# Odd keys on VectorE, two mask parts shared, six places in the order of work changed, in a fused attention and FFN kernel

## The chip, the cores and the metric

The kernel runs on one core of one Trainium2 chip. The metric is the device time of one execution in microseconds. Before the change it is 1919.49 us, the median of 3 runs (1918.47 to 1920.70). The engines are TensorE (PE in the profile; PEld is its weight load), VectorE (DVE), ScalarE (ACT), GpSimd (POOL) and SyncE (SP, which issues the DMAs).

## The reference

64 images of 3x224x224 are cut into 196 patches of 16x16, each multiplied by a 768x256 embedding, plus bias and position; 32 text rows are appended, so each image has 228 rows of 256. Then one transformer layer:

```python
h = h + attn(layernorm(h))     # 16 heads of 16, causal, softmax(q k / 4), Wo, bo
h = h + ffn(layernorm(h))      # x / rms(x), ternary weights, up 256 -> 1024, gelu, / rms, ternary, down
```

All is float32 at the boundary; the ternary weights are sign(w) where |w| is above half the mean of |w|.

## The kernel before

**Pairs and stages.** The 64 images go as 32 pairs. Step t (0 to 32, then an ending) works on four pairs at once, each in another stage: pair t is embedded, normalized and gets its queries and keys (A); pair t-1 gets its values and its score maxima by rows (B); pair t-2 gets its exponentials by columns and its weighted values, which are repacked by DMA and divided by their sums (C); pair t-3 goes through projection, FFN and result (D). A step has six rounds, k = 0 to 5. Steps 3 to 31 have all four stages.

**Scores.** The four PSUM banks of `score` are filled twice in each round. First `scores_rows(t, u, k)` computes scores of pair t-1 by rows; VectorE takes their maxima (`maxima_unit`, L1014). Then `scores_columns` computes scores of pair t-2 (of pair t-1 in rounds 4 and 5) by columns, with the maxima already taken off through the queries, and ScalarE takes the exponential of all four banks in one instruction (`exponential`, L694). After it the banks are **seeded** for the next `scores_rows`: a mask of 0 and -1e30 is copied in (`seed`, L715 on ScalarE, L1037 on VectorE), and `scores_rows` accumulates on it. `SEEDS` says which banks each engine seeds in which round: before the change ScalarE all four, but in round 1 ScalarE banks 0 and 1 and VectorE banks 2 and 3. Each seed waits for the exponential of its own round (`a["exp"]`), and the next round's `scores_rows` waits for every seed.

**Banks of the other matmuls.** Three PSUM banks (`dense`) go round by the written list `DENSE`: the entry with number n uses bank n mod 3, and `emptied` makes each entry wait until the last one in that bank has been read. So the values `v0` (entry 2) wait for `mt1` (entry 29 of the step before), whose reader is `maxima_in_queries` (L1043, semaphore `v["mq"]`); `emb0` (3) waits for `o0` (0), read by `residual` (`v["h2"]`); `o0` waits for `qk2` (27), read by `queries`; `o1` for `qk3` (28), read last by the odd keys; `xt0` (23) waits for `dn0` (20), read by `final(., ., 0)` (`v["fin"]`).

**Orders.** Each engine's queue is in order and written out by hand in its `step`. In what follows, the order of VectorE in round 0 is: `maxima_unit(t-1, 0)`, `seed(t, 0)`, `maxima_in_queries(t-2, u, 1)`, `second_moments(t-3)` (residual of both blocks, moments, `ve2`); round 1 begins with `scale_of(t-3)`, which needs GpSimd's powers of `ve2`, and then come `maxima_unit(t-1, 1)` and `seed(t, 1)`. TensorE in round 0: `scores_rows`, `projection(t-3)`, `weighted_values(t-2, 1)`, `scores_columns(t-2, 2)`, `values(t-1, 0)`, `embed(t, 0, 0, 3)`; in round 1 `scores_rows`, `embed(t, 0, 3, 6)`, `weighted_values(t-2, 2)`, `scores_columns(t-2, 3)`. ScalarE in round 1: `normalized` of pair t-3 (needs `scale_of`), `hidden_columns(t, 0)`, `unscaled`, `exponential`. GpSimd in round 0: `variance_powers(t-3)` ahead of the `causal` mask of the exponentials. The context of pair t-2 is `collect` (L977: reciprocal and product), `context_hi` (ScalarE) and `context_lo` (L986). `keys` (L1066) on VectorE writes the keys of the even heads, `odd_keys` (L746) on ScalarE those of the odd heads, from the same bank.

Of the kernel before, what the change touches and what calls it, by code (L numbers as in the profile page):

```python
# [6 lines left out]
ALU = mybir.AluOpType  # L7
ACT = mybir.ActivationFunctionType
# [15 lines left out]
T2 = 2 * S  # L24
# [5 lines left out]
ROUNDS = 6  # L30
# [10 lines left out]

SEEDS = {"act": {0: (0, 4), 1: (0, 2), 2: (0, 4), 3: (0, 4), 4: (0, 4), 5: (0, 4)}, "vector": {1: (2, 4)}}

# [31 lines left out]
def build(nc, x, txt, w_embed, b_embed, pos, wqkvo, bo, w_upT, w_downT, out):  # L75
    with ExitStack() as ctx:
# [3 lines left out]
        def sem(name):  # L80
            return ctx.enter_context(nc.semaphore(name))
# [30 lines left out]
        km = sb("km", [128, 2, 2, 2, T2], F32)  # L112
        pmask = sb("pmask", [128, 2], F32)
# [52 lines left out]

        a = {n: sem("a_" + n) for n in ["pix", "emb", "xt", "q", "v0", "exp", "raw", "km",
                                        "ct", "x2t", "gelu", "sq", "w", "xn", "xn2", "seed"]}
# [11 lines left out]
        def count(per, pair, k):  # L180


            return (min(pair, NPAIR - 1) if isinstance(pair, int) else pair) * per + k
# [14 lines left out]
        def emptied(pair, name, k):  # L198

            if pair == P and name in SPARE_BANK:  # L200
                return a["exp"], count(ROUNDS, L, ROUNDS)
            m = SEQUENCE.index((pair, name, k))
            for before, other, j in reversed(SEQUENCE[:m]):
                if DENSE.index((other, j)) % 3 == DENSE.index((name, k)) % 3:
                    if other == "qk":
                        return (a["km"], count(2, before, j // 2 + 1)) if j % 2 else (a["q"], count(4, before, j + 2))
                    return released[other], count(PER[other], before, j + 1)
            return a["w"], 1
# [9 lines left out]
        def seeded(t, k):  # L218

            return live(columns_of(t, k)[0]) and live(t if k == ROUNDS - 1 else t - 1)  # L220

        def seeds_done(who, t, k):
            return sum(1 for s in range(t + 1) for j in sorted(SEEDS[who]) if seeded(s, j) and (s, j) <= (t, k))

# [120 lines left out]
        def _(eng):  # L345
# [161 lines left out]
            def scores_rows(t, u, k):  # L507

                b, third = divmod(k, 3)
                if b == 0:  # L510
                    eng.wait_ge(a["q"], count(4, t - 1, third + 2))
                    eng.wait_ge(v["km"], count(2, t - 1, 1 if third == 0 else 2))
                    eng.wait_ge(a["km"], count(2, t - 1, 2 if third == 2 else 1))

# [55 lines left out]
            def maxima_rows(pair, b):  # L570

                eng.wait_ge(v["max"], count(ROUNDS, pair, 3 * b + 3))
                eng.wait_ge(*emptied(pair, "mt", b))
                for m in range(2):
                    for qb in range(2):
                        c0 = m * S + qb * R
                        last = nc.tensor.transpose(bank_of("mt", b)[:, c0:c0 + R], mx[:, m, qb], ident[0:R, 0:R])
                last.then_inc(pe["mt"], 1)

            def step(t, hs):  # L580
                u = hs % 2
                A, Bm, Cc, Dd = live(t), live(t - 1), live(t - 2), live(t - 3)
                for k in range(ROUNDS):
# [6 lines left out]
                    if Dd and k == 2:  # L590
                        for m in range(8):
                            up(t - 3, m)
                    if A and k == 3:
                        hidden_rows(t, 0)
                        hidden_rows(t, 1)
# [18 lines left out]
                    if Bm and k == 1:  # L614
                        values(t - 1, 1)
                    if Bm and k == 2:
                        maxima_rows(t - 1, 0)
                    if A and k == 2:
# [62 lines left out]
        def _(eng):  # L681
# [33 lines left out]
            def seed(t, k):  # L715
                if k in SEEDS["act"] and seeded(t, k):
                    pair, q = columns_of(t, k)
                    eng.wait_ge(a["exp"], count(ROUNDS, pair, q + 1))
                    act(*seed_of(t, k, SEEDS["act"][k]), ACT.Copy).then_inc(a["seed"], 1)  # L719

# [16 lines left out]
            def queries(pair, u, m):  # L737
# [4 lines left out]
                for par in range(2):  # L742
                    act(qm[:, par, u, m], bank_of("qk", 2 * m)[:, 0:T2], ACT.Copy,  # L743
                        scale=pmask[:, par:par + 1]).then_inc(a["q"], 1)

            def odd_keys(pair, u, m):  # L746

                eng.wait_ge(v["km"], count(2, pair, m + 1))
                act(km[:, u, m, 1], bank_of("qk", 2 * m + 1)[:, 0:T2], ACT.Identity,
                    bias=minus[:, 0:1], scale=pmask[:, 1:2]).then_inc(a["km"], 1)  # L750

# [49 lines left out]
            def step(t, hs):  # L801
# [3 lines left out]
                for k in range(ROUNDS):  # L805
# [8 lines left out]
                    if Dd and k == 2:  # L814
                        for m in range(8):
                            gelu(t - 3, m)
                            if 3 <= m < 7:
                                square(t - 3, m - 3)
                    if A and k == 3:
                        hidden_columns(t, 1)  # L820
                    if Dd and k == 3:
# [12 lines left out]
                    if A and k == 5:  # L834
                        if began(t - 1):
                            eng.wait_ge(pe["v"], count(2, t - 1, 2))
                        hi_part("xt", 0, aT[0], t)
                        hi_part("xt", 1, aT[0], t)
                        queries(t, u, 0)
                        odd_keys(t, u, 0)  # L840
                    exponential(*columns_of(t, k))
# [8 lines left out]
                    if Bm and k == 1:  # L850
                        value_rows(t - 1, 1 - u, 1)
                    if Dd and k == 2:
                        square(t - 3, 4)
                        square(t - 3, 5)
                    if Cc and k == 3:
                        context_hi(t - 2, 0)
                    if following and k == 3:
                        pixels_hi(t + 1, 0)
                        pixels_hi(t + 1, 1)
                    if Cc and k == 5:  # L860
                        context_hi(t - 2, 1)
                    if A and k == 5:
                        queries(t, u, 1)
                        odd_keys(t, u, 1)

# [40 lines left out]
        def _(eng):  # L906
# [130 lines left out]
            def seed(t, k):  # L1037
                if k in SEEDS["vector"] and seeded(t, k):
                    pair, q = columns_of(t, k)
                    eng.wait_ge(a["exp"], count(ROUNDS, pair, q + 1))  # L1040
                    nc.vector.tensor_copy(*seed_of(t, k, SEEDS["vector"][k])).then_inc(v["seed"], 1)

# [23 lines left out]
            def keys(pair, u, m):  # L1066
                eng.wait_ge(pe["qk"], count(4, pair, 2 * m + 2))
                if began(pair - 2):
                    eng.wait_ge(pe["st"], count(ROUNDS, pair - 2, ROUNDS))
                ts(km[:, u, m, 0], bank_of("qk", 2 * m + 1)[:, 0:T2], pmask[:, 0:1], minus[:, 1:2],  # L1070
                   ALU.mult, ALU.add).then_inc(v["km"], 1)

# [26 lines left out]
            def step(t, hs):  # L1099
                u = hs % 2  # L1100
                A, Bm, Cc, Dd = live(t), live(t - 1), live(t - 2), live(t - 3)
                for k in range(ROUNDS):
# [45 lines left out]
                    if Bm and k == 2:  # L1148
                        maxima_in_queries(t - 1, 1 - u, 0)
                    if Cc and k == 2:  # L1150
                        collect(t - 2, 0)
                    if A and k == 3:
# [8 lines left out]
                        if began(t - 1):  # L1161
                            eng.wait_ge(p["rstd1"], count(1, t - 1, 1))
                        ts(ve1[:], mv1[:, :, 1:2].rearrange("p j o -> p (j o)"), EPS, None,
                           ALU.add).then_inc(v["ve1"], 1)
                    if Cc and k == 3:
                        context_lo(t - 2, 0)
                    if Dd and k == 4:
                        mean_squares(t - 3)
                    if A and t + 1 < NPAIR and k == 4:
                        pixels_lo(t + 1, 0)  # L1170
# [247 lines left out]
```

## Time and profile before

| | |
|---|---|
| median of 3 runs | 1919.49 us |
| the profiled execution | 1917.52 us, its span 1915.8 us |
| busy share of the span | PE 90%, DVE 76%, ACT 74%, POOL 46% |
| length of a step in the steady part | 56.92 us (the first `queries` start at 869.54 and at 926.46) |
| granted clock of TensorE, mean | 0.983 |

A busy share is an average over rounds with different limits. The rows of a timeline give the start, the busy time and, in brackets, the idle time of the engine just before and what ended it.

### The profile page before, as it was taken

The page shows a single profiled execution, that of the slowest core. Times are in us where ns is not written, and L with a number is a line of the kernel's source. Part 1 is how long each engine was busy: PE and PEld are TensorE (multiplying, and loading weights), DVE is VectorE, ACT ScalarE, POOL GpSimd, SP SyncE. Part 2 cuts the span into 40 slices and gives each one's busy share as a digit, 9 for nine tenths or more (in the row PEclk, how much of TensorE's full clock was granted, in tenths as well). Part 3 has the DMA queues.
Part 4 walks back from the last instruction along what each step waited for, and adds up shares of the span by engine and source line. Part 5 has one row for each costly group of instructions (what it writes and reads, how often), then busy time and mean ns, then how long its engine had stood idle before and what let it go on. Part 6 is the DMA issues. An engine that isn't in the chain of part 4 may idle for free.

```text
span 1915.8 us, 49452 instructions
## 1 busy us (share of the span) xinstructions
PE 1733.0 (90%) x20178; PEld 1401.9 (73%) x20178; DVE 1448.5 (76%) x2530; ACT 1410.4 (74%) x1915; POOL 874.5 (46%) x713
## 2 busy tenths in 40 slices
PE   5779999999999999999999999999999999999876
PEld 4667777777777777777787777777777777777655
DVE  5667777788777788777778777778877778877745
ACT  3458777778777777887777877777877777787753
POOL 2225444455444455544455544445544445554334
PEclk8889999999999999999999999999999999999988
DMA  4111011111011111111111101111101111100010
GB/s 170 31 41 44 21 49 51 53 49 49 20 45 49 52 49 49 32 33 49 53 51 48 42 24 49 51 53 49 49 18 47 49 52 49 49 25 15 22 30 23
DMA packets 64921, 85.60 MB, mean 45 GB/s; under 512 B 14306, under 2 KB 55750, under 8 KB 64440
## 3 DMA queue, kind: packets, MB, share of 16 engines
q1 hardware_dynamic: 64696, 82.44, 14.0%
q8 instruction: 160, 2.62, 0.6%
q14 instruction: 65, 0.53, 0.1%
HBM read 45.03 MB, written 14.94 MB: 31 GB/s over the span
## 4 chain that ended last, share of the span: by engine, by line
PE 41%; DVE 22%; ACT 21%; issue 14%; DMA 1%; SPq 1%; POOL 0%; ACTq 0%; DVEq 0%; POOLq 0%
PE dense L347 23%; PE score L347 13%; ACT pr L712 12%; DVE gl L995 6%; PE pvps L347 4%; DVE rs L981 3%; ACT score L719 2%; DVE qm L1048 2%; DVE mx L1029 2%; ACT qm L743 2%; DVE mx L1027 2%; DVE mx L1025 2%; ACT sq L735 2%; ACT ct_hi L776 2%; ACT g L727 1%
## 5 line engine op out<-in xcount | busy, mean ns | idle before, releaser
L712 ACT ACTIVATE pr<-score,shift 114x1824 f32<-114x1824 f32 x190 | 338.6, 1782 | 99.2 <-PE score L347 98.9
L1286 POOL TENSOR_SCALAR_AFFINE_SELECT pr<-pr 114x1368 f32<-114x1368 f32 x190 | 244.3, 1286 | 362.7 <-ACT pr L712 362.7
L347 PE MATMUL score<-km,qm 32*114 32x228 f32 (+1 forms) x4096 | 202.1, 322 | 64.8 <-ACT score L719 44.2
L1305 POOL TENSOR_TENSOR acc<-acc,sq 128x456 f32<-128x456 f32 x190 | 238.5, 1255 | 34.1 <-ACT sq L735 11.3
L347 PE MATMUL score<-qm,km 32*114 32x114 f32 (+1 forms) x4096 | 204.2, 325 | 44.8 <-DVE mx L1029 27.4
L995 DVE TENSOR_TENSOR gl<-g 128x456 f16<-128x456 f32 x256 | 227.3, 936 | 20.1 <-ACT g L727 19.5
L347 PEld LDWEIGHTS score<-km,qm 32*114 32x114 f32 x4096 | 158.0, 173 | 107.2 <-issue 63.6
L347 PE MATMUL dense<-wdn,g 128*114 128x256 bf16 x992 | 225.3, 276 | 1.5 <-ACT g L727 1.1
L347 PEld LDWEIGHTS score<-qm,km 32*114 32x114 f32 x4096 | 157.8, 175 | 93.1 <-issue 53.0
L347 PE MATMUL dense<-wdn,gl 128*114 128x256 bf16 x992 | 221.6, 273 | 0.0
L787 ACT ACTIVATE cxraw<-pvps 128x456 f32<-128x456 f32 x128 | 69.7, 545 | 202.3 <-PE pvps L347 202.3
L719 ACT ACTIVATE score<-above 114x1368 f32<-114x1368 bf16 (+1 forms) x187 | 204.8, 1095 | 5.9
L347 PE MATMUL pvps<-pr,vp 114*32 114x228 f32 x4048 | 177.9, 317 | 0.6 <-POOL km L1286 0.4
L1025 DVE TENSOR_REDUCE mx<-score 114x4 f32<-114x912 f32 x128 | 141.0, 1101 | 32.8 <-PE score L347 32.8
L1317 POOL TENSOR_TENSOR pw<-ve,exps 114x8 f32<-114x8 f32 x32 | 53.1, 1661 | 237.9 <-DVE ve L1192 237.9
L347 PEld LDWEIGHTS pvps<-pr,vp 114*32 114x32 f32 x4048 | 111.8, 111 | 59.8 <-issue 22.8
L347 PE MATMUL dense<-pT_hi,we_hi 128*128 128x392 f32 x384 | 138.9, 362 | 10.6 <-DVE we_lo L932 10.6
L727 ACT ACTIVATE g<-dense 128x456 f32<-128x456 f32 x256 | 138.2, 552 | 13.0 <-PE dense L347 10.8
L347 PE MATMUL dense<-xT_hi,wup 128*128 128x456 f16 x512 | 141.2, 358 | 3.5 <-DVE xT_lo L975 3.5
L735 ACT ACTIVATE sq<-g 128x456 f32<-128x456 f32 x256 | 141.5, 578 | 3.2 <-POOL acc L1305 3.2
L347 PE MATMUL dense<-xT_lo,wup 128*128 128x456 f16 x512 | 141.0, 357 | 0.0
L1029 DVE TENSOR_REDUCE mx<-score 114x8 f32<-114x912 f32 x128 | 140.6, 1098 | 0.0
(147 smaller groups left out, 4232.2 us busy)
## 6 DMA issues: line engine op xcount, KB each, us to landing
xin<-x SPq DMA_DIRECT2D x64, 588.0 KB, 4.8
cxraw<-cxraw SPq DMA_DIRECT2D x512, 28.5 KB, 1.8
out<-h SPq DMA_DIRECT2D x64, 228.0 KB
rs<-cxraw SPq DMA_DIRECT2D x256, 28.5 KB, 1.8
h<-txt SPq DMA_DIRECT2D x32, 64.0 KB, 3.2
km<-wqkvo SPq DMA_DIRECT2D x1, 1024.0 KB, 10.7
h<-w_upT SPq DMA_DIRECT2D x1, 1024.0 KB, 11.4
km<-w_embed SPq DMA_DIRECT2D x1, 768.0 KB, 5.4
```

The costliest lines, as they stand in the source:

```text
L347: return nc.tensor.matmul(*args, **kw)
L712: act(probs(pair, q), score[0:R, :, 0:4 * R], ACT.Exp, bias=shift[:, 0:1], scale=float(HD) ** -0.5).then_inc(a["exp"], 1)
L719: act(*seed_of(t, k, SEEDS["act"][k]), ACT.Copy).then_inc(a["seed"], 1)
L727: act(g[:, m], bank_of("up", m)[:, 0:T2], ACT.Gelu).then_inc(a["gelu"], 1)
L735: act(sq[:, m % 4], g[:, m], ACT.Square).then_inc(a["sq"], 1)
L787: act(raw[:, k % 2].rearrange("p y s -> p (y s)"), pvps[:, 0:T2], ACT.Copy).then_inc(a["raw"], 1)
L981: nc.vector.reciprocal(rs[:, b], rs[:, b]).then_inc(v["rs"], 1)
L995: tt(gl[:, m], g[:, m], hi_view(g[:, m]), ALU.subtract).then_inc(v["gl"], 1)
L1025: nc.vector.tensor_reduce(mx[:, 1, 1, 32 - 16 * third:128:32], score[0:R, :, 0:2 * R], AX.X, ALU.max)
L1029: nc.vector.tensor_reduce(mx[:, third - 1, 0].rearrange("p (i y d) -> p i y d", i=4, y=2)[:, :, :, 0], score[0:R, :, 2 * R:4 * R].rearrang ...
L1286: nc.gpsimd.affine_select(out=blocks, in_=blocks, compare_op=ALU.is_ge, fill=0.0, base=0, pattern=[[0, 4], [0, n], [1, R]], channel_multip ...
L1305: tt(acc[:], sq[:, 0] if m == 1 else acc[:], sq[:, m % 4], ALU.add).then_inc(p["acc"], 1)
```

## The change

- The odd keys go from ScalarE (`odd_keys`, two a step) to VectorE: `keys` now writes both halves.
- The seed of round 0 is shared as that of round 1 is: ScalarE seeds banks 0 and 1, VectorE banks 2 and 3.
- Six places in the orders: on TensorE `maxima_rows(t-1, 0)` goes ahead of the columns' scores of round 2; on ScalarE `hidden_columns(t, 1)` goes from the head of round 3 to behind the seed of round 2, and the second `queries` go ahead of `context_hi(t-2, 1)`; on VectorE `collect(t-2, 0)` goes from round 2 to round 3 behind the maxima, `context_lo(t-2, 0)` from round 3 to round 4 behind `mean_squares`, and so behind the maxima of round 4 too; and with the odd keys gone from ScalarE, the exponential and seed of round 5 follow the first `queries` directly.

```diff
-SEEDS = {"act": {0: (0, 4), 1: (0, 2), 2: (0, 4), 3: (0, 4), 4: (0, 4), 5: (0, 4)}, "vector": {1: (2, 4)}}
+SEEDS = {"act": {0: [(0, 2)], 1: [(0, 2)], 2: [(0, 4)], 3: [(0, 4)], 4: [(0, 4)], 5: [(0, 4)]},
+         "vector": {0: [(2, 4)], 1: [(2, 4)]}}
...
-                        return (a["km"], count(2, before, j // 2 + 1)) if j % 2 else (a["q"], count(4, before, j + 2))
+                        return (v["km"], count(4, before, j + 1)) if j % 2 else (a["q"], count(4, before, j + 2))
...
-                    eng.wait_ge(v["km"], count(2, t - 1, 1 if third == 0 else 2))
-                    eng.wait_ge(a["km"], count(2, t - 1, 2 if third == 2 else 1))
+                    eng.wait_ge(v["km"], count(4, t - 1, third + 2))
...
+                    if Bm and k == 2:
+                        maxima_rows(t - 1, 0)
                     if A and k == 3:
                         hidden_rows(t, 0)
                         hidden_rows(t, 1)
...
-                    if Bm and k == 2:
-                        maxima_rows(t - 1, 0)
...
-            def odd_keys(pair, u, m):
-
-                eng.wait_ge(v["km"], count(2, pair, m + 1))
-                act(km[:, u, m, 1], bank_of("qk", 2 * m + 1)[:, 0:T2], ACT.Identity,
-                    bias=minus[:, 0:1], scale=pmask[:, 1:2]).then_inc(a["km"], 1)
...
-                    if A and k == 3:
-                        hidden_columns(t, 1)
...
                         queries(t, u, 0)
-                        odd_keys(t, u, 0)
                     exponential(*columns_of(t, k))
                     seed(t, k)
...
+                    if A and k == 2:
+                        hidden_columns(t, 1)
                     if Dd and k == 2:
                         square(t - 3, 4)
                         square(t - 3, 5)
...
+                    if A and k == 5:
+                        queries(t, u, 1)
                     if Cc and k == 5:
                         context_hi(t - 2, 1)
-                    if A and k == 5:
-                        queries(t, u, 1)
-                        odd_keys(t, u, 1)
...
-                    eng.wait_ge(a["exp"], count(ROUNDS, pair, q + 1))
-                    nc.vector.tensor_copy(*seed_of(t, k, SEEDS["vector"][k])).then_inc(v["seed"], 1)
+                    for banks in SEEDS["vector"][k]:
+                        eng.wait_ge(a["exp"], count(ROUNDS, pair, q + 1))
+                        nc.vector.tensor_copy(*seed_of(t, k, banks)).then_inc(v["seed"], 1)
...
-                ts(km[:, u, m, 0], bank_of("qk", 2 * m + 1)[:, 0:T2], pmask[:, 0:1], minus[:, 1:2],
-                   ALU.mult, ALU.add).then_inc(v["km"], 1)
+                for par in range(2):
+                    ts(km[:, u, m, par], bank_of("qk", 2 * m + 1)[:, 0:T2], pmask[:, par:par + 1], minus[:, 1 - par:2 - par],
+                       ALU.mult, ALU.add).then_inc(v["km"], 1)
...
-                    if Cc and k == 2:
+                    if Cc and k == 3:
                         collect(t - 2, 0)
...
-                    if Cc and k == 3:
-                        context_lo(t - 2, 0)
                     if Dd and k == 4:
                         mean_squares(t - 3)
+                    if Cc and k == 4:
+                        context_lo(t - 2, 0)
                     if A and t + 1 < NPAIR and k == 4:
                         pixels_lo(t + 1, 0)
```

## Rows read from the trace of the kernel before

**Rows 1.** Window of one step: us, busy PE, PEld, DVE, ACT, POOL, clock, DMA, GB/s.

```profile
869.00:926.00 57.00, 53.44 (x630) 43.26 (x629) 44.65 (x79) 44.14 (x60) 27.48 (x23) 1.00 0.15 45
```

**Rows 2.** Waits: who waited for whom, us in total, times, longest.

```profile
DVE score L1041 <- ACT pr L712: 120.0, 31, 4.0
```

**Rows 3.** Timeline of PE, rounds 5, 0 and 1.

```profile
869.85 1.04 PE L347 MATMUL score<-qm,km 32*114 32x228 f32 x16
...
874.26 1.04 PE L347 MATMUL score<-km,qm 32*114 32x228 f32 x16 [0.30 <-ACT score L719]
875.82 0.35 PE L347 MATMUL dense<-wa_hi,ct_hi 128*114 128x256 f32 x1 [0.52 <-ACT qm L743]
...
880.12 1.05 PE L347 MATMUL score<-qm,km 32*114 32x114 f32 x24
881.11 0.38 PE L347 MATMUL dense<-wa_hi,aT_hi 128*114 128x256 f32 x1
...
888.69 1.05 PE L347 MATMUL score<-qm,km 32*114 32x114 f32 x24
```

**Rows 4.** Timeline of ACT, rounds 5, 0 and 1.

```profile
870.75 0.73 ACT L749 ACTIVATE km<-dense,minus,pmask 128x456 f32<-128x456 f32 x1
871.38 1.77 ACT L712 ACTIVATE pr<-score,shift 114x1824 f32<-114x1824 f32 x1
...
874.06 0.57 ACT L776 ACTIVATE ct_hi<-cxraw 128x456 fp32r<-128x456 f32 x1
874.53 1.15 ACT L743 ACTIVATE qm<-dense,pmask 128x456 f32<-128x456 f32 x2
...
881.30 1.79 ACT L712 ACTIVATE pr<-score,shift 114x1824 f32<-114x1824 f32 x1 [0.49 <-PE score L347]
...
889.87 1.78 ACT L712 ACTIVATE pr<-score,shift 114x1824 f32<-114x1824 f32 x1 [0.49 <-PE score L347]
```

**Rows 5.** Timeline of DVE, rounds 5, 0 and 1.

```profile
873.61 0.75 DVE L1070 TENSOR_SCALAR km<-dense,pmask,minus 128x456 f32<-128x456 f32 x1 [0.75 <-PE dense L347]
...
875.36 1.11 DVE L1023 TENSOR_REDUCE mx<-score 114x4 f32<-114x912 f32 x1
...
877.40 1.28 DVE L1048 SCALAR_TENSOR_TENSOR qm<-dense,spare,qm 128x456 f32<-128x456 f32 x2
...
884.30 0.58 DVE L1076 TENSOR_SCALAR nb<-mv,sc 114x1 f32<-114x1 f32 x4
...
891.69 0.87 DVE L1041 CAST score<-above 114x684 f32<-114x684 bf16 x1 [3.88 <-ACT pr L712]
```

**Rows 6.** Timeline of DVE, and of PE at its end, rounds 2 to 5.

```profile
904.79 1.56 DVE L981 RECIPROCAL rs<-rs 128x228 f32<-128x228 f32 x1
...
907.40 1.09 DVE L1023 TENSOR_REDUCE mx<-score 114x4 f32<-114x912 f32 x1
...
909.43 1.27 DVE L1061 TENSOR_TENSOR h<-dense,posb 114x512 f32<-114x512 f32 x2
...
915.77 0.57 DVE L1076 TENSOR_SCALAR nb<-mv,rstd 114x1 f32<-114x1 f32 x4
...
918.36 1.37 DVE L971 TENSOR_TENSOR pT_lo<-xin,pT_hi 128x1176 fp32r<-128x1176 f32 x1
...
921.11 0.88 DVE L1093 SCALAR_TENSOR_TENSOR h<-dense,ssq,h 114x256 f32<-114x256 f32 x2
...
922.17 0.94 PE L395 MATMUL dense<-ident,xn 114*128 114x114 f32 x8
```

**Rows 7.** Two lines by themselves: count, shortest, median and longest in ns.

```profile
L1323 POOL TENSOR_TENSOR ssq<-ssq,exps x32: 1012/2072/2077, 178.5 to 1907.4; 114x4 f32<-114x4 f32 x32
...
L989 DVE TENSOR_TENSOR ct_lo<-cxraw,ct_hi x64: 623/634/1446, 117.6 to 1874.6; 128x456 fp32r<-128x456 f32 x64
```

**Rows 8.** A PE wait in step 32, and the window behind it (last three: clock, DMA, GB/s).

```profile
1795.51 1.05 PE L347 MATMUL score<-km,qm 32*114 32x228 f32 x24 [2.08 <-ACT score L719]
...
1797.10:1803.90 6.80, 6.34 (x64) 5.38 (x57) 2.51 (x3) 4.29 (x7) 1.06 (x1) 0.50 0.09 26
```

More of the change, by code:

```diff
@@ L165, in build @@
                                           "o", "x2t", "up", "ss", "dn", "init"]}
-        a = {n: sem("a_" + n) for n in ["pix", "emb", "xt", "q", "v0", "exp", "raw", "km",
+        a = {n: sem("a_" + n) for n in ["pix", "emb", "xt", "q", "v0", "exp", "raw",
                                         "ct", "x2t", "gelu", "sq", "w", "xn", "xn2", "seed"]}
@@ L222, in seeds_done @@
         def seeds_done(who, t, k):
-            return sum(1 for s in range(t + 1) for j in sorted(SEEDS[who]) if seeded(s, j) and (s, j) <= (t, k))
+            return sum(len(SEEDS[who][j]) for s in range(t + 1) for j in SEEDS[who] if seeded(s, j) and (s, j) <= (t, k))
         def seed_of(t, k, banks):
@@ L718, in seed @@
                     eng.wait_ge(a["exp"], count(ROUNDS, pair, q + 1))
-                    act(*seed_of(t, k, SEEDS["act"][k]), ACT.Copy).then_inc(a["seed"], 1)
+                    for banks in SEEDS["act"][k]:
+                        act(*seed_of(t, k, banks), ACT.Copy).then_inc(a["seed"], 1)
             def gelu(pair, m):
```

## The prediction

> **What bounds the kernel now.** I read the window of one step first: in 57.00 us PE is busy 53.44, DVE 44.65, ACT 44.14, POOL 27.48 us, at full clock [rows 1]. So TensorE paces the steady part, with some 3.5 us of it idle a step; what is to be won is that idle time, and every new stall of PE longer than a little is a loss. The list of waits shows the largest wait of VectorE for a transfer of banks: its seed of round 1 waits 120.0 us in 31 steps for the exponential [rows 2], 3.88 us in the step shown, and lasts 0.87 us [rows 5]. In round 1 nothing urgent stands behind it. The timelines of step 16 then say what stands behind the same place in round 0. PE runs the columns' scores at 880.12 and the values of pair t-1 at 881.11 without a gap [rows 3], because `maxima_in_queries` was done at 878.68 (877.40 and 1.28 us) [rows 5] and had freed their bank.
>
> **The change, round 5 and the head of round 0.** The odd keys (0.73 us, twice, [rows 4]) leave ScalarE and cost VectorE two operations of about 0.75 us, as their even twins do [rows 5]. In rounds 0 and 1 the exponential starts 1.18 us after the columns' scores start (880.12 to 881.30, 888.69 to 889.87 [rows 3, 4]); in round 5 that would be 871.03 where it is 871.38, since odd keys lie ahead of it. That is 0.35 us. The second queries now run ahead of `context_hi`, 0.47 us from start to start (874.06 to 874.53 [rows 4]). So the queries are done 0.8 us earlier, and the projection, which waits for them (875.82, 0.52 us idle [rows 3]), starts at 875.03. The odd keys on VectorE end at about 873.61 + 1.42 = 875.03 too, and only its second bank waits for them: cost nothing, hidden by the first bank's matmuls. `context_lo` waits for the later `context_hi` until some 875.4, so the maxima of round 0 (875.36, [rows 5]) start at 876.15 and end at 878.3. That is hidden: the columns' scores come at 880.12 - 0.79 = 879.33.
>
> **The wait that is added.** The new seed on VectorE waits for round 0's exponential, which starts at 879.33 + 1.18 = 880.51 and ends at 882.30 (1.79 us [rows 4]). VectorE stands from 878.3 to 882.3. Behind the seed in its queue are `maxima_in_queries`, the residual, the moments, `ve2`; GpSimd's powers and then `scale_of` and the maxima of round 1 hang on these. Seed 882.34 to 883.2, `maxima_in_queries` from 883.14 to 884.4. PE's values wait for it and start at 884.5, not 881.11: a stall of about 4 us (879.33 + 1 = 880.3 to 884.5). From `maxima_in_queries` to the end of the biases of `scale_of` it is 884.88 - 877.40 = 7.48 us [rows 5]: now 890.6. Then the two maxima of round 1 take 2.1 us (two of 1.1 [rows 5]), to 892.7, and the columns' scores wait for them: 892.83, not 888.69 [rows 3]. ScalarE's `normalized` waits for the same biases and delays nothing more. **Term 1: 892.83 - 888.69 = 4.14 us a step**, the head's gain already in it. Bounds: 3.4 (only the stall of the values, 884.5 - 881.11, if the rest is caught up) and 5.7 (all of the idle time of a seed, 3.88, with seed and maxima behind it, 0.87 and 1.1, at the columns' place). ScalarE's half seed of round 0 is shorter, but the rows' scores behind it now come later than both seeds: worth nothing.
>
> **Can later rounds give it back?** From the exponential of round 1 on, all four engines are late together, so only the moves count. `maxima_rows` of round 2 goes ahead of the scores; the exponential there waits for ScalarE's table load: nothing. `hidden_columns` and `collect` moved would bring the maxima of round 3 from 907.40 to about 906.4 [rows 6]. But `collect` now stands between those maxima and `hidden`: 2.61 us from start to next start (904.79 to 907.40). Maxima end 908.57, collect 911.15, and `hidden` to the biases was 909.43 to 915.77, of which some 4.6 us are work without `context_lo` and its wait: 915.75. So the maxima of round 4 start where they started, and the 0.9 us won in round 3 is idle time in round 4: nothing, bounds -0.4 and +0.4 us, since a product of two SBUF tiles takes between 0.63 and 1.45 us [rows 7].
>
> **Term 2, the end of round 4.** `context_lo` now comes ahead of `pixels_lo`, which started at 918.36 and lasted 1.37 us [rows 6]. Behind it come the square roots of GpSimd, `final` at 921.11 to 921.99, and `xt` at 922.17 [rows 6], whose bank waits for `final`: no slack. `context_lo` takes 0.63 us, and that alone fits between 919.73 and 921.11, where two small operations and the wait for the root of GpSimd lie. But GpSimd's root took 2.07 us as a rule where its shortest took 1.01, and `context_lo` up to 1.45 where it mostly takes 0.63 [rows 7]: whichever of the two engines came second in such places was held. The root can now slip in between `context_lo` and `pixels_lo`. Held for 0.8 us (1.45 - 0.63), `pixels_lo` ends at 921.1, `final` 1.3 us later, `xt` starts at 922.55. I take **+0.4 us**, by the nearest row, the same instruction held; bounds 0 (no holding) and 0.6 (held for the whole 1.01). The Trainium skill (SBUF — State Buffer, Who interferes with whom) says that a VectorE instruction with two SBUF inputs and a GpSimd instruction that reads SBUF exclude each other, and that the later one is blocked for the whole instruction. By that rule this term is the 0.6, which makes the total 2080 us; the trace agrees as far as [rows 7] go.
>
> **Term 3, the clock.** Where PE waited 2.08 us in step 32, a stretch of 6.8 us at half the clock (0.50, that is 1.2 GHz) followed [rows 8]. The new stall is 4 us in each step. A stretch half as long, 3.4 us, at half the clock would cost 1.7 us of matmul work. From the values to the columns' scores of round 1 PE has 888.69 - 881.11 = 7.58 us, some 7.3 of it work [rows 3]; starting at 884.5 it is done at 891.8, 1.0 us ahead of 892.83. So I take **+0.6 us**. Bounds 0 (the clock stays) and 2.4 (6.8 / 2 - 1.0).
>
> **The sum.** 4.14 + 0.4 + 0.6 = 5.14, say 5.1 us in each of the 29 full steps (3 to 31): 148 us. Steps 2 and 32 have the same seed with a part of what hangs on it, 3.4 us each: 7 us. 1917.5 (the profiled execution) + 155 = 2072.5. The median of the runs is 2 us above the profiled execution, so its forecast is 2074 us.
>
> **Rivals.** (a) Terms 2 and 3 are nothing: 29 x 4.14 + 7 = 127, 2046 us. For it: the full steps now hold the clock at 1.00 [rows 1], and each term rests on an inference from another place. 0.22. (b) The whole hold in term 2: 2080 us. 0.12. (c) The clock falls for 6.8 us a step: 4.14 + 0.4 + 2.4 = 6.9, 2126 us. For it speaks that [rows 8] show this length after a shorter wait; against it, that the stall ends in dense work. 0.14. (d) Faster: the wait of VectorE hides. Then the step keeps only the head's gain, 0.79 us: 29 x 0.79 = 23, 1896 us. It decides at one point: `maxima_in_queries` must be done before PE has finished the columns' scores at about 880.3, where the values begin. VectorE has reserves there (idle from 878.3), which speaks for it; but the seed waits for an exponential of these very scores, which speaks against it so strongly that only a misreading of the banks' round would save it. 0.06. That the change does not do what it says would need the seed to be elsewhere in VectorE's queue; the text of the code excludes it.
>
> **How the numbers follow.** My forecast has 0.46, the rivals 0.22, 0.12, 0.14 and 0.06. The range leaves out (c) and (d), 0.20 together, and takes in term 1's lower bound (29 x 3.4 + 7 = 106, with the median 2025) for the greater part: 2030 to 2115. A measurement of this kernel can tell about 0.2%, 4 us, from no change. Slower by more than that: all but (d) and a remainder, 0.93; faster 0.06; same 0.01.
>
> **What would show it.** After the change VectorE waits some 4 us before its seed in round 0 as well, so its wait for the exponential is near 240 us; PE waits about 4 us a step for L1048 ahead of the values, a wait that is not in the list now; the columns' scores of round 1 still wait for the maxima, those of round 3 hardly; a step is 61 to 62.5 us long. Term 2 is right if `final` of block 0 starts later behind `pixels_lo` and `xt` waits for it; term 3 if windows behind the stall show a clock under 1. I am wrong if PE does not wait for L1048, or if the seed's wait is there and the step is under 60 us, because something later gives the time back.

## The result and the profile after

The changed kernel takes 2161.1 us (median of 4 runs, 2154.81 to 2166.33), the kernel before 1918.98 us beside it: 1.126 times as long, 95% interval 1.123 to 1.129. The forecast was 2074 us, range 2030 to 2115. The direction was right, the size was not. The profiled execution has a span of 2164.6 us, against 1915.8.

From the page of the profile: busy time, granted clock in 40 slices, and the chain that ended last by engine:

```profile
PE 1867.9 (86%) x20178; PEld 1534.4 (71%) x20178; DVE 1479.6 (68%) x2625; ACT 1361.1 (63%) x1851; POOL 872.5 (40%) x713
...
PEclk8779999999999999999999999999999999999888
...
PE 70%; ACT 12%; DVE 9%; issue 7%; DMA 1%; POOL 1%; SPq 0%; DVEq 0%; ACTq 0%; POOLq 0%
```

PE executes the same 20178 matmuls and is busy 135 us longer. Waits alone don't do that: it works at a lower clock for part of the time. The 9s of the slices hide it; the windows below do not.

Three lines of the list of waits (who waited for whom, us in total, times, longest):

```profile
DVE score L1035 <- ACT pr L712: 251.3, 62, 4.6
...
PE dense L348 <- DVE qm L1042: 125.9, 31, 4.1
...
PE dense L348 <- DVE h L1055: 49.1, 29, 1.7
```

L1035 is the seed on VectorE (L1041 before, [rows 2]: 120.0 us in 31 steps, now 251.3 in 62). The second line is the wait of the values for `maxima_in_queries`, new and as forecast: 4.06 us a step. The third is new too, and was not forecast: PE waits 1.69 us in each full step for `hidden` (L1055).

The timeline of VectorE in a full step, first rounds 0 and 1, then rounds 3 and 4 ([rows 5, 6] answer to it):

```profile
990.65 1.10 DVE L1016 TENSOR_REDUCE mx<-score 114x4 f32<-114x912 f32 x1
...
997.02 0.87 DVE L1035 CAST score<-above 114x684 f32<-114x684 bf16 x1 [4.26 <-ACT pr L712]
997.81 1.28 DVE L1042 SCALAR_TENSOR_TENSOR qm<-dense,spare,qm 128x456 f32<-128x456 f32 x2
...
1004.70 0.58 DVE L1071 TENSOR_SCALAR nb<-mv,sc 114x1 f32<-114x1 f32 x4
...
1029.26 1.57 DVE L974 RECIPROCAL rs<-rs 128x228 f32<-128x228 f32 x1
1030.86 0.63 DVE L977 TENSOR_TENSOR cxraw<-cxraw,rs 128x456 f32<-128x456 f32 x1
1031.41 1.28 DVE L1055 TENSOR_TENSOR h<-dense,posb 114x512 f32<-114x512 f32 x2
...
1040.68 0.62 DVE L982 TENSOR_TENSOR ct_lo<-cxraw,ct_hi 128x456 fp32r<-128x456 f32 x1
1041.22 1.37 DVE L964 TENSOR_TENSOR pT_lo<-xin,pT_hi 128x1176 fp32r<-128x1176 f32 x1
...
1042.92 0.88 DVE L1088 SCALAR_TENSOR_TENSOR h<-dense,ssq,h 114x256 f32<-114x256 f32 x2
```

And of PE in the same step:

```profile
994.03 1.05 PE L348 MATMUL score<-qm,km 32*114 32x114 f32 x24
999.14 0.56 PE L348 MATMUL dense<-wa_hi,aT_hi 128*114 128x256 f32 x1 [4.06 <-DVE qm L1042]
...
1001.85 0.53 PE L348 MATMUL dense<-pT_hi,we_hi 128*128 128x392 f32 x1
...
1004.92 1.24 PE L348 MATMUL score<-km,qm 32*114 32x228 f32 x24
...
1009.20 1.05 PE L348 MATMUL score<-qm,km 32*114 32x114 f32 x24
...
1029.40 1.05 PE L348 MATMUL score<-qm,km 32*114 32x114 f32 x24
1032.15 0.32 PE L348 MATMUL dense<-wdn,g 128*114 128x256 bf16 x1 [1.69 <-DVE h L1055]
```

The values take 2.71 us from their start to the first matmul of the embedding (999.14 to 1001.85), the embedding's nine matmuls 3.07 us. A matmul of 128x256 that lasted 0.38 us [rows 3] lasts 0.56. Windows inside the step show why (busy us of PE, PEld, DVE, ACT, POOL; clock; DMA):

```profile
999.00:1005.00 6.00, 5.86 (x25) 5.41 (x25) 3.95 (x18) 0.64 (x1) 2.39 (x2) 0.50 0.02 5
1033.00:1036.00 3.00, 3.00 (x16) 3.00 (x15) 1.68 (x10) 3.00 (x4) 1.59 (x3) 0.50 0.11 35
1038.00:1045.00 7.00, 7.00 (x118) 6.18 (x111) 5.16 (x9) 3.93 (x5) 2.01 (x2) 1.00 0.04 13
```

In the first two, behind the two new waits, the granted clock is 0.50, 1.2 GHz; in the third it is 1.00, 2.4 GHz. Each of the two waits is followed by one such half-clock stretch, and elsewhere in the step the clock is 1.00. Their ends, found with shorter windows:

```profile
998.52:1005.35 6.83, 6.21 (x25) 5.76 (x29) 4.70 (x19) 0.64 (x1) 2.74 (x2) 0.50 0.03 9
1032.65:1036.06 3.41, 3.41 (x19) 3.41 (x18) 2.06 (x11) 3.41 (x4) 2.00 (x3) 0.50 0.11 35
```

So the first lasts 6.8 us and begins 0.6 us before the wait ends, and the second lasts 3.4 us and begins 0.5 us behind the wait's end.

**The ruler for all that follows** is the exponential of each round on ScalarE, six a step. In the timeline of ScalarE (rounds 0 to 5, then 0 again):

```profile
995.21 1.78 ACT L712 ACTIVATE pr<-score,shift 114x1824 f32<-114x1824 f32 x1 [0.49 <-PE score L348]
1010.38 1.78 ACT L712 ACTIVATE pr<-score,shift 114x1824 f32<-114x1824 f32 x1 [0.49 <-PE score L348]
...
1022.01 1.28 ACT L712 ACT_TABLE_LOAD   x1 [0.32 <-PE score L348]
1023.31 1.78 ACT L712 ACTIVATE pr<-score,shift 114x1824 f32<-114x1824 f32 x1
1030.58 1.78 ACT L712 ACTIVATE pr<-score,shift 114x1824 f32<-114x1824 f32 x1 [0.49 <-PE score L348]
1042.36 1.78 ACT L712 ACTIVATE pr<-score,shift 114x1824 f32<-114x1824 f32 x1 [0.49 <-PE score L348]
1050.60 1.79 ACT L712 ACTIVATE pr<-score,shift 114x1824 f32<-114x1824 f32 x1 [0.30 <-PE score L348]
1060.08 1.78 ACT L712 ACTIVATE pr<-score,shift 114x1824 f32<-114x1824 f32 x1 [0.49 <-PE score L348]
```

The distances of these starts, in us, read in the same way in every kernel (typical full step; where the clock makes steps differ, the two values seen):

| kernel | 0-1 | 1-2 | 2-3 | 3-4 | 4-5 | 5-0 | step |
|---|---|---|---|---|---|---|---|
| before | 8.57 | 12.63 | 8.25 | 8.94 | 8.60 | 9.93 | 56.92 |
| after | 15.15 | 12.93 | 7.27 | 11.78 | 8.24 | 9.46 | 64.85 |
| e1, seed of round 0 on ScalarE alone | 8.57 | 12.93 | 7.28 | 10.10 (11.78) | 8.25 | 9.47 | 56.60 (58.26) |
| e5, after with the stall of round 0 filled | 13.42 | 12.92 | 7.28 | 10.11 | 8.25 | 9.48 | 61.45 |
| e14, after with two places mended | 8.40 | 12.93 | 7.51 | 8.34 | 8.24 | 9.46 | 54.88 |

### The profile page after: what moved, and what is told of

It reads as the page before. It is cut to its first block, busy times and chain, and to the rows that moved or that the text cites. A ratio compares the mean times of both kernels' runs of the same rounds, so it can differ in the third digit from the quotient of the medians.

```text
span 2164.6 us, 49449 instructions
## 1 busy us (share of the span) xinstructions
PE 1867.9 (86%) x20178; PEld 1534.4 (71%) x20178; DVE 1479.6 (68%) x2625; ACT 1361.1 (63%) x1851; POOL 872.5 (40%) x713
## 4 chain that ended last, share of the span: by engine, by line
PE 70%; ACT 12%; DVE 9%; issue 7%; DMA 1%; POOL 1%; SPq 0%; DVEq 0%; ACTq 0%; POOLq 0%
PE dense L348 45%; PE score L348 17%; ACT pr L712 8%; PE pvps L348 6%; DVE rs L974 2%; DVE qm L1042 2%; ACT L712 2%; DVE mx L1020 2%; ACT score L720 1%; DVE score L1035 1%; PE dense L396 1%; PE dense L577 1%; DVE h L1055 1%; DMA h<-txt 1%; POOL acc L1300 0%
## 5 line engine op out<-in xcount | busy, mean ns | idle before, releaser
L1281 POOL TENSOR_SCALAR_AFFINE_SELECT pr<-pr 114x1368 f32<-114x1368 f32 x190 | 255.8, 1346 | 403.5 <-ACT pr L712 403.5
L348 PE MATMUL dense<-wdn,g 128*114 128x256 bf16 x992 | 272.3, 311 | 50.6 <-DVE h L1055 49.1
L348 PE MATMUL dense<-wdn,gl 128*114 128x256 bf16 x992 | 268.4, 307 | 0.0
L1035 DVE CAST score<-above 114x684 f32<-114x684 bf16 x62 | 54.2, 874 | 251.3 <-ACT pr L712 251.3
L348 PE MATMUL dense<-wa_hi,aT_hi 128*114 128x256 f32 x256 | 95.7, 374 | 126.5 <-DVE qm L1042 125.9
L348 PEld LDWEIGHTS dense<-wdn,g 128*114 128x114 bf16 x992 | 151.4, 153 | 60.0 <-DVE h L1055 54.3
L720 ACT ACTIVATE score<-above 114x1368 f32<-114x1368 bf16 (+1 forms) x187 | 187.1, 1000 | 5.9
L348 PE MATMUL dense<-pT_hi,we_hi 128*128 128x392 f32 x384 | 156.4, 407 | 10.3 <-DVE we_lo L925 10.3
L348 PEld LDWEIGHTS dense<-wa_hi,aT_hi 128*114 128x114 f32 x256 | 60.7, 237 | 132.5 <-DVE qm L1042 131.5
L348 PEld LDWEIGHTS dense<-wdn,gl 128*114 128x114 f16 x992 | 150.5, 152 | 0.0
```

Source lines behind the costliest of these rows:

```text
L348: return nc.tensor.matmul(*args, **kw)
L720: act(*seed_of(t, k, banks), ACT.Copy).then_inc(a["seed"], 1)
L1035: nc.vector.tensor_copy(*seed_of(t, k, banks)).then_inc(v["seed"], 1)
L1281: nc.gpsimd.affine_select(out=blocks, in_=blocks, compare_op=ALU.is_ge, fill=0.0, base=0, pattern=[[0, 4], [0, n], [1, R]], channel_multip ...
```

## The experiments

Theory: the place of the seed of round 0 in VectorE's queue is the main loss, the place of `collect` ahead of `hidden` the second, and each of the two waits of PE draws the clock down besides. Rivals: work moved to VectorE costs by itself; the clock costs nothing; the other moves are to blame.

**e1_unshared.** The change without the shared seed of round 0.

```diff
-SEEDS = {"act": {0: [(0, 2)], 1: [(0, 2)], 2: [(0, 4)], 3: [(0, 4)], 4: [(0, 4)], 5: [(0, 4)]},
-         "vector": {0: [(2, 4)], 1: [(2, 4)]}}
+SEEDS = {"act": {0: [(0, 4)], 1: [(0, 2)], 2: [(0, 4)], 3: [(0, 4)], 4: [(0, 4)], 5: [(0, 4)]},
+         "vector": {1: [(2, 4)]}}
```

> The changed kernel with the seed of round 0 back on ScalarE alone; all else as changed. Theory (the added wait in front of VectorE's queue in round 0 is the main loss, the wait of the FFN's second product for `hidden`, now behind `collect`, the second, and each draws the clock down): the wait of PE for L1042-like maxima_in_queries is gone, the half-clock stretch in round 0 too; the wait of PE for `hidden` stays at about 1.7 us. 1905 to 1925 us if the clock holds there, 1950 to 1970 if the second half-clock stretch stays. Rival (odd keys on VectorE or the moves cost most): over 2050 us.

1921.9 us (before 1919.9 beside it). The whole loss is gone when this one part is left out; what is left of the change comes out even. The list of waits:

```profile
DVE score L1035 <- ACT pr L712: 105.8, 31, 3.9
...
PE dense L348 <- DVE h L1055: 49.1, 29, 1.7
```

The wait for `hidden` is there as in the changed kernel, but a half-clock stretch of 3.4 us followed it in only 6 of the 29 full steps; such a step is 1.66 us longer (58.26 for 56.60).

**e2_only_shared.** The kernel before and only that part.

```diff
-SEEDS = {"act": {0: (0, 4), 1: (0, 2), 2: (0, 4), 3: (0, 4), 4: (0, 4), 5: (0, 4)}, "vector": {1: (2, 4)}}
+SEEDS = {"act": {0: (0, 2), 1: (0, 2), 2: (0, 4), 3: (0, 4), 4: (0, 4), 5: (0, 4)}, "vector": {0: (2, 4), 1: (2, 4)}}
```

> The kernel before with only the seed of round 0 shared. Theory: the stall of the values in full and one half-clock stretch a step: step 56.9 + 4.9 + 1.0 to 1.7 = about 63.2, 2100 us (2075 to 2120). Rival (the clock is not drawn down by this stall alone): 2064 us. Rival (the loss comes from odd keys and moves): 1920 us.

2098.1 us, 178 us above the kernel before: the odd keys and the moves have no part in these. The other 64 us of the loss come only when both are in, since e1, with the moves and without this part, is even. They are mostly the clock's: from round 0 to 1 it is here 13.68 to 14.99 us, by whether the half-clock stretch lasts 3.4 or 6.8 us, where the changed kernel has some 15.15 us in each step, and from round 3 to 4 it is 8.93 us, with no second stretch.

**e3_wait_only.** The kernel before with VectorE's wait and no work.

```diff
                     if Cc and k == 0:
+                        eng.wait_ge(a["exp"], count(ROUNDS, t - 2, 3))
                         maxima_in_queries(t - 2, u, 1)
```

> The kernel before, VectorE waiting in round 0 for the exponential ahead of maxima_in_queries but seeding nothing: the wait without the work. Theory (the wait is the loss, the 0.87 us of seeding is only its tail): 0.8 us a step less than with the shared seed, 2050 to 2095 us. Rival (work on VectorE or both engines in the score banks cost the time): 1918 us.

2068.9 us. The wait alone, with nothing done for it, costs 149 us, a half-clock stretch of 3.4 us behind it in each step included; the 0.87 us of seeding behind it adds 29, in part because some stretches are then 6.8 us long. The waits of VectorE and, behind it, of PE:

```profile
DVE qm L1048 <- ACT pr L712: 172.1, 31, 5.9
...
PE dense L347 <- DVE qm L1048: 102.2, 31, 3.6
```

**e4_hidden_first.** The change with `collect` behind `hidden` and the moments of round 3.

```diff
-                    if Cc and k == 3:
-                        collect(t - 2, 0)
                     if A and k == 3:
                         hidden(t, hs, 0)
...
                            ALU.add).then_inc(v["ve1"], 1)
+                    if Cc and k == 3:
+                        collect(t - 2, 0)
```

> The changed kernel with `collect` in round 3 behind `hidden` and the moments, not ahead of them. Theory: PE's wait for `hidden` (1.7 us a step) and the half-clock stretch behind it (1.7 us) go: step 64.85 - 3.4 = 61.5, 2065 us (2045 to 2085). Rival (the clock falls there whatever the wait): 2112 us. Rival (this order is worth nothing): 2161 us.

2107.0 us, between theory and rival. PE's wait for `hidden` and the stretch behind it are gone, but from round 3 to 4 it is 10.67 us, not the 8.4 that 3.4 us less would give. The columns' scores of round 4 now wait 0.97 us for maxima that stand behind `collect` (L1022; such waits of PE are 37.4 us in all against 8.8 in the changed kernel), and ScalarE is later still: its `context_hi` waits 2.51 us for the product of `collect`, and from there it works without idle time up to the exponential.

```profile
1009.34 0.58 ACT L771 ACTIVATE ct_hi<-cxraw 128x456 fp32r<-128x456 f32 x1 [2.51 <-DVE cxraw L977]
...
1014.37 1.77 ACT L712 ACTIVATE pr<-score,shift 114x1824 f32<-114x1824 f32 x1
```

PE's scores start at 1011.91, so by them alone the exponential could have started 1.18 us later, at 1013.09; ScalarE's own queue holds it for the other 1.3 us. My expectation had forgotten that 2.6 us of work moved past one wait stand in front of the next, in this queue and in ScalarE's.

**e5_filled.** The change with PE kept at work in the stall of round 0. The matmuls add nothing to the output.

```diff
+                    if Cc and Bm and k == 0:
+                        eng.wait_ge(a["raw"], count(4, t - 2, 1))
+                        for i in range(18):
+                            mm(pvps[:, 0:T2], wa[0][:, 0, 0, 0:128], we[0][:].rearrange("p a b -> p (a b)")[:, 0:T2], start=True, stop=True,
+                               skip_group_check=True)
                     if Bm and k == 0:
                         values(t - 1, 0)
```

> The changed kernel with 18 matmuls of no use (128x456 each, about 0.2 us, into the free bank of the weighted values) between the columns' scores of round 0 and the values: PE works where it stood, every wait stays. Theory (the stall's half-clock stretch costs up to 1.7 us of work in a step, on top of the wait): no half-clock stretch in round 0, distance of the exponentials of rounds 0 and 1 13.4 us and not 15.2; 2110 us (2095 to 2125), lower if the stretch in the FFN's second product goes as well. Rival (the clock costs nothing, the wait alone is the loss): 2161 us, or more where the added matmuls outlast the wait.

2066.8 us: 94 us less than the changed kernel, by adding work. The added matmuls in the timeline of PE, and the values behind them:

```profile
827.18 4.03 PE L348 MATMUL pvps<-we_hi,wa_hi 128*128 128x456 f32 x18
831.31 0.38 PE L348 MATMUL dense<-wa_hi,aT_hi 128*114 128x256 f32 x1
...
832.82 0.34 PE L348 MATMUL dense<-pT_hi,we_hi 128*128 128x392 f32 x1
```

The values take 1.51 us from their start to the embedding (831.31 to 832.82), not 2.71. On VectorE the chain behind the seed is as the prediction has it, 7.47 us from `maxima_in_queries` to the end of the biases (7.48 forecast) and the maxima of round 1 right behind them:

```profile
829.97 1.28 DVE L1047 SCALAR_TENSOR_TENSOR qm<-dense,spare,qm 128x456 f32<-128x456 f32 x2
...
836.87 0.57 DVE L1076 TENSOR_SCALAR nb<-mv,sc 114x1 f32<-114x1 f32 x4
837.36 1.10 DVE L1023 TENSOR_REDUCE mx<-score 114x4 f32<-114x912 f32 x1
```

In the changed kernel these maxima started 0.96 us behind the biases' end, at 1006.23: there they waited for the rows' scores, which the half clock had made late.

Windows of one step each (clock behind the busy times):

```profile
700.00:760.00 60.00, 55.94 (x637) 45.55 (x638) 44.28 (x80) 41.63 (x57) 27.39 (x22) 1.00 0.13 39
760.00:822.00 62.00, 57.80 (x655) 46.76 (x650) 45.87 (x82) 42.94 (x60) 27.39 (x22) 1.00 0.14 43
```

The clock is 1.00 throughout, the distance from round 0 to 1 is 13.42 us as expected, and the stretch in the FFN's second product is gone too though its wait still stands at 1.69 us (11.78 us fell to 10.11).

**e6_filled_twice.** As e5, and 7 such matmuls ahead of `down(t - 3, 0, part)` in round 3.

> As e5_filled, and 7 such matmuls in the wait for `hidden` ahead of the FFN's second product. Theory: no half-clock stretch is left in the full steps; both waits stay; step 64.85 - 1.7 - 1.7 = 61.4, 2062 us (2045 to 2080). Rival (the clock costs nothing): 2161 us.

2068.9 us, the same step of 61.45 us as e5: the second filling had nothing left to win.

**e13_filled_second.** The 7 matmuls alone, without the 18.

> The changed kernel with the 7 useless matmuls in the wait for `hidden` alone; the stall of round 0 stays empty. Theory A (each half-clock stretch belongs to its own wait): the stretch in the FFN's second product goes, that of round 0 stays, 2110 us. Theory B (the second stretch comes only with the first, by where the steps fall, since filling the first alone removed both): the time depends on the new length of the step and lies between 2080 and 2161 us with some stretch in the FFN's second product left.

2088.6 us. The stretch in round 3 is gone (10.11 us), the one in round 0 stays, as theory A has it; but it is mostly 3.4 us long now, not 6.8, and costs 0.55 us (13.97 for 13.42), not 1.73. So 2110 was 21 us too much. A stretch belongs to a wait; how long it is, and whether a wait of 1.69 us brings one at all, changes with the rest of the step.

**e7_seed_late.** The change with the seed of round 0 at another place of VectorE's queue.

```diff
-                    seed(t, k)
+                    if k:
+                        seed(t, k)
...
                     if Dd and k == 0:
                         second_moments(t - 3)
+                    if k == 0:
+                        seed(t, k)
```

> The changed kernel with VectorE's seed of round 0 behind maxima_in_queries and second_moments, not ahead of them: same work, same engines, another place in the queue. Theory (what stood behind the waiting seed is the loss): VectorE comes to the seed about when the exponential ends, the stall of the values goes: 1905 to 1930 us, as e1_unshared. Rival (sharing the banks with VectorE in round 0 costs by itself): over 2000 us.

1930.4 us, just above the expectation. The stall is gone (8.40 us from round 0 to 1), and sharing the banks costs nothing. A stretch of 3.4 us behind the wait for `hidden` stood in 10 full steps, 1.7 us each.

**e9_unshared_mt_back.** e1 with `maxima_rows` of round 2 back behind the columns' scores.

> e1_unshared with maxima_rows of round 2 back behind the columns' scores. Theory (ScalarE's table load in round 2 waits for these scores, which the move makes 0.4 us later, and the exponential behind it with them): distance of the exponentials of rounds 1 and 2 back from 12.93 to 12.63 us, 1913 us. Rival (that 0.3 us has another cause, the longer seeds' order or hidden_columns): 1922 us, distance 12.93.

1914.6 us, distance from round 1 to 2 12.63 us. So this move costs 0.30 us where it stands.

**e10_unshared_collect_back.** e1 with `collect` back in round 2 and all other moves kept.

```diff
-                    if Cc and k == 3:
+                    if Cc and k == 2:
                         collect(t - 2, 0)
```

> e1_unshared with `collect` back in round 2; context_lo stays in round 4. Theory: PE's wait for `hidden` goes, the exponential of round 3 comes 1.0 us later than in e1_unshared (maxima behind collect again), that of round 4 1.7 us nearer to it, since the biases no longer wait for context_lo: rounds 2 to 4 together 16.6 us, not 17.4; 1895 to 1905 us. Rival (context_lo late costs what it gives): 17.2 us, 1912 us.

1865.9 us, 29 us below the lower end of what was expected. From round 2 to 4 it is 15.86 us (7.51 + 8.35), not 16.6. `maxima_rows` ahead of the scores brings the maxima to VectorE sooner, `collect` behind it ends sooner, and the maxima of round 3 are no longer late.

**Three versions timed several times each.** e12_head_only: the kernel before with the odd keys on VectorE and the second queries first. e8_head_and_share: that and the shared seed, late as in e7. e11_best_orders: e7 with `collect` and `maxima_rows` back in their old places.

> The kernel before with only the odd keys on VectorE and the second queries ahead of context_hi, no shared seed in round 0: what e8_head_and_share has beside the shared seed. Theory: 0.8 us a step, 1894 to 1898 us; the shared seed is worth 2 to 6 us. Rival (the shared seed made most of e8's gain): 1915 us.

1896.2 us, ratio to before 0.988 (0.987 to 0.990).

> The changed kernel with the seed of round 0 late as in e7_seed_late, and maxima_rows, hidden_columns, collect and context_lo back in their places of before: what stays of the change is the odd keys on VectorE, the second queries first, and the shared seed. Theory: the head's gain (0.8 us a step, seen in the distances of the exponentials of rounds 4, 5 and 0) stays and nothing is given back: step 56.0 to 56.2, 1892 to 1898 us. Rival (the collect and hidden_columns moves carried the gain): 1920 us.

1893.7 us, ratio 0.986 (0.984 to 0.987). The head's gain is 0.8 us a step. The shared seed, late, adds 0.2 us a step by the traces (55.93 for 56.09); by the times alone the two versions can't be told apart.

> The changed kernel with the seed of round 0 late, `collect` back in round 2 and maxima_rows back behind the scores: the parts of the change that the runs so far show as gains or as free. Theory: e8_head_and_share less some 0.5 us a step from context_lo in round 4: 1876 to 1884 us. Rival: as e8_head_and_share, 1894 us.

1885.6 us, ratio 0.982 (0.981 to 0.984): less was won than expected. From round 3 to 4 it is 8.34 us, 0.6 less than in e8, but from 2 to 3 8.64, 0.4 more; which of the two moves in which it differs from e8 (`hidden_columns`, `context_lo`) does that was not tried.

**e14_two_edits.** The whole change with e7's edit and e10's.

> The changed kernel with two lines moved: the seed of round 0 behind second_moments, and `collect` back in round 2. Theory (these two places in VectorE's queue, with the clock that they draw down, are the whole loss): as e10_unshared_collect_back less 0.2 us a step for the shared seed, 1858 to 1864 us. Rival (the shared seed late costs more than it gives once the other waits are gone, since it holds back the maxima of round 1): 1870 to 1885 us.

1864.3 us (1861.19 to 1866.11), ratio 0.971 (0.969 to 0.973), 297 us below the changed kernel and 56 us below the one before. It is the same work on the same engines, with two places in one queue mended. Beside e11 it shows what `maxima_rows` ahead of the scores is worth, the only thing in which they differ: 54.88 us a step for 55.71, 21 us in all. So that move costs 0.30 us where it stands and gives 1.13 us from round 2 to 3 (7.51 for 8.64), once `collect` is back in round 2. VectorE comes to the seed of round 0 without any wait for it (the row has no idle time), and `maxima_in_queries` runs 4.6 us ahead of it:

```profile
746.34 1.28 DVE L1042 SCALAR_TENSOR_TENSOR qm<-dense,spare,qm 128x456 f32<-128x456 f32 x2
...
750.97 0.87 DVE L1035 CAST score<-above 114x684 f32<-114x684 bf16 x1
```

## Why the prediction was right in direction and wrong in size

The step grew by 64.85 - 56.92 = 7.93 us; forecast was 5.1. Term by term, from the table:

- **Term 1, the seed's wait, head's gain in it: forecast 4.14, measured 4.02.** With the clock taken out (e5), the distance from round 0 to 1 grew by 13.42 - 8.57 = 4.85, and the head gave 0.36 + 0.47 = 0.83 back. The stall of the values (4.06 us) and the new wait of VectorE (4.26 us) were forecast at about 4 us each, and the head's gain at 0.8. (The upper bound was summed wrong: 3.88 + 0.87 + 1.1 is 5.85, not 5.7. Nothing rests on it.) e2 and e3 show that it is the wait and its place, e7 that it is not the work.
- **Term 2, `context_lo` ahead of `pixels_lo`: forecast 0.4, measured 0.** From round 4 to 5 it is 8.24 us, the 8.60 of before less the 0.35 of the odd keys; it is 8.24 us in e14 too, where no wait for `hidden` could hide a cost. `pixels_lo` lasts 1.37 us as before; in this place only GpSimd's root is held, and its median fell from 2072 ns [rows 7] to 1324 ns:

```profile
L1318 POOL TENSOR_TENSOR ssq<-ssq,exps x32: 1022/1324/1407, 198.1 to 2156.1; 114x4 f32<-114x4 f32 x32
```

  The hold of 0.8 us that I took from [rows 7] belonged to the old place of `context_lo`, where it fell together with GpSimd's mask of the exponentials in every full step. In the new place it takes 0.62 us, so the move ended a hold and brought none. The kernel before:

```profile
913.94 1.42 POOL L1286 TENSOR_SCALAR_AFFINE_SELECT pr<-pr 114x1368 f32<-114x1368 f32 x1
...
914.41 1.44 DVE L989 TENSOR_TENSOR ct_lo<-cxraw,ct_hi 128x456 fp32r<-128x456 f32 x1 [1.54 <-ACT ct_hi L776]
```

  The rule cited from the Trainium skill (SBUF — State Buffer, Who interferes with whom) agrees with these two rows, but does not show on `pixels_lo`: that started at 1041.22, right behind `context_lo`, while the root (1040.84, 1.32 us) still ran, and took its usual 1.37 us. By the rule this term would have been 0.6.
- **"Can later rounds give it back?": forecast nothing, measured 0.5 worse.** `maxima_rows` ahead of the scores costs 0.30 us (e9). I had written that the exponential waits for ScalarE's table load anyway; but the table load itself now waits for the scores (in the changed kernel it starts at 1022.01, after 0.32 us of idle time that PE's scores end), so both come later. Rounds 2 to 4 cost 0.20 without the clock (17.39 in e5 for 17.19 before): my account of the moves ended at VectorE's maxima and missed that `dn0` (entry 20 of `DENSE`) waits for the bank of `ht0` (17), which `hidden` frees. `hidden` behind `collect` makes PE wait 1.69 us there.
- **Term 3, the clock: forecast 0.6, measured 3.40.** This is the step of the prediction that failed. It cost 15.15 - 13.42 = 1.73 us in round 0 and 11.78 - 10.11 = 1.67 in round 3. I priced a single stretch of 3.4 us and set 1.0 us of slack against it. In round 0 the stretch is 6.8 us, which rival (c) had priced at 2.4; and there is a second one of 3.4 us, behind the wait for `hidden` that I had missed, where PE has no slack: half of 3.4 is about the 1.67 lost. Filling the stall with useless matmuls (e5) takes both away and 94 us with them.
- **Together** 4.02 + 0.30 + 0.20 + 3.40 = 7.92, the measured growth of 7.93. Over 29 full steps that is 230 us; the spans differ by 249, so the steps at both ends cost 19 and not the 7 of the sum. These were not taken apart.

The likeliest case had the mechanism of the loss and its main term right. Rival (d) (faster) fell with the stall of PE that it excluded, rival (a) with the clock, and rival (b) with term 2. Rival (c) came nearest, 35 us short, but not by its mechanism alone: it had the length of the stretch in round 0 right, priced it at 2.4 us where it cost 1.73, counted 0.4 us for a term 2 that was not there, and had neither the second stretch nor the 0.5 us of the later rounds. In part these errors cancel, which is luck.

**What stays open:** why the same wait of 1.69 us is followed by a half-clock stretch in all full steps of the changed kernel, in 10 of e7 (eight of them one after another), in 6 of e1 and in none of e5. That it hangs on where the steps fall is only argued. Open too is why the stretch in round 0 lasts 6.8 us in some kernels and steps and 3.4 in others.

## What to carry to other kernels

An instruction that waits is priced by what stands behind it in its queue, not by its own length: 0.87 us of seeding, put ahead of an operation that frees a bank, cost some 180 us (e2), and the same seeding behind that operation, the residual and the moments gained 0.2 us a step by the traces (e8). When work is moved in a queue, follow each bank that the work behind it frees, and the next wait too, not only the engine's own next step. A stall of PE of even 2 us in every step is to be priced twice, as a wait and as the half-speed work that may follow it; the cheap test is to fill the stall with useless matmuls and see whether the time falls.

## What was not expected of the hardware

- Eighteen added matmuls in each step made the kernel 94 us faster (2066.8 for 2161.1 us): VectorE's wait and PE's wait for `hidden` stand where they stood, and the work of PE behind both places runs at the full clock.
- A wait of PE of 1.69 us was enough for a stretch of 3.4 us at half the clock behind it, 1.67 us of loss; the same wait in e5 was followed by no such stretch.
- ScalarE's table load of 1.28 us was not done during its wait for the scores (0.32 us in 30 steps of the changed kernel): it started when they had arrived, and the exponential came behind it, 0.30 us later than with no such wait (e9).
